# Transposes of window-attention probabilities with 113 instead of 128 stationary columns

### What is the reference?

```python
q, k, v = (qkv[0], qkv[1], qkv[2])
attn = jnp.einsum('bhnd,bhmd->bhnm', q, k) * scale
...
attn = attn + bias[None]
...
attn = attn.reshape(B, nW, h, N, N) + mask[None, :, None]
attn = jax.nn.softmax(attn.reshape(B * nW, h, N, N), axis=-1)
out = jnp.einsum('bhnm,bhmd->bhnd', attn, v).transpose(0, 2, 1, 3).reshape(B * nW, N, C)
out = out @ proj_w.T + proj_b
```

### Which lines change?

The transposes read only the first 113 of the 128 columns of their block and write 113 partitions of PSUM. The copies to `prob_t` take 113 partitions, and the value product contracts over 113 partitions of `v` and `prob_t`.

```diff
-QUERIES = 64 + N
+QUERIES = KEYS = 64 + N
...
             def copy_prob_t_0(n):
                 act.wait_ge(pt_mm[1], n + 1)
-                act.activation(prob_t[:, 0:2, :, :, :].rearrange("p g n e k -> p (g n e) k"),
-                               two_banks("transposes_0").rearrange("p g (n k) -> p (g n) k", k=64)[:, :, 0:N],
+                act.activation(prob_t[0:KEYS, 0:2, :, :, :].rearrange("p g n e k -> p (g n e) k"),
+                               two_banks("transposes_0")[0:KEYS].rearrange("p g (n k) -> p (g n) k", k=64)[:, :, 0:N],
                                ACT.Copy).then_inc(pt_ready[0], 1)
...
             def copy_prob_t_1(n):
                 act.wait_ge(pt_mm[3], n + 1)
-                act.activation(prob_t[:, 2:4, :, :, :].rearrange("p g n e k -> p (g n e) k"),
-                               two_banks("transposes_1").rearrange("p g (n k) -> p (g n) k", k=64)[:, :, 0:N],
+                act.activation(prob_t[0:KEYS, 2:4, :, :, :].rearrange("p g n e k -> p (g n e) k"),
+                               two_banks("transposes_1")[0:KEYS].rearrange("p g (n k) -> p (g n) k", k=64)[:, :, 0:N],
                                ACT.Copy).then_inc(pt_ready[1], 1)
...
                 for p in range(PAIRS):
                     m = (g * PAIRS + p) * 2
-                    ins = pe.transpose(to[:, p * 128:p * 128 + QUERIES],
-                                       prob[0:QUERIES, n % 2, m:m + 2, :].rearrange("q e k -> q (e k)"),
+                    ins = pe.transpose(to[0:KEYS, p * 128:p * 128 + QUERIES],
+                                       prob[0:QUERIES, n % 2, m:m + 2, :].rearrange("q e k -> q (e k)")[:, 0:KEYS],
                                        ident[0:QUERIES, 0:QUERIES])
...
-                        ins = pe.matmul(bank("prob_by_v")[32 * g:32 * g + 32, w * N:(w + 1) * N], v[:, n % VS, w, 32 * g:32 * g + 32],
-                                        prob_t[:, g, w // 2, w % 2, :], start=True, stop=True, tile_position=(0, 32 * g))
+                        ins = pe.matmul(bank("prob_by_v")[32 * g:32 * g + 32, w * N:(w + 1) * N], v[0:KEYS, n % VS, w, 32 * g:32 * g + 32],
+                                        prob_t[0:KEYS, g, w // 2, w % 2, :], start=True, stop=True, tile_position=(0, 32 * g))
```

### What does the profiler show before the change?

The page is one execution under the profiler, slowest core; times in us unless marked ns, Lnnn a source line. Parts: engine busy times, 40 slices in busy tenths (PEclk is TensorE's granted clock), DMA queues, the critical chain, the costliest instruction groups (busy, mean ns, idle before and its releaser), DMA issues.

```text
span 507.4 us, 15827 instructions; the slowest of 8 cores (504.9 to 507.4 us)
## 1 busy us (share of the span) xinstructions
PE 480.9 (95%) x6888; PEld 356.9 (70%) x6888; DVE 462.5 (91%) x679; ACT 457.0 (90%) x750; POOL 312.2 (62%) x208
## 2 busy tenths in 40 slices
PE   6967899999999999999999999999999999999886
PEld 6655677777777777777777777777777777777653
DVE  6899999999999999999999999999999999986621
ACT  3425999999999999999999999999999999999974
POOL 4136677767766676667666676667666676665530
PEclk9695999999999999999999999999999999999999
DMA  7350121222211221222211221222211220000000
GB/s 177 108 187 5 60 93 62 79 79 80 77 44 55 79 92 63 80 79 78 79 34 62 81 93 62 78 79 79 73 33 70 80 92 1 19 19 18 17 17 33
DMA packets 18692, 34.21 MB, mean 67 GB/s; under 512 B 1803, under 2 KB 16830, under 8 KB 18622
## 3 DMA queue, kind: packets, MB, share of 16 engines
q1 hardware_dynamic: 18622, 33.19, 19.8%
HBM read 26.68 MB, written 6.43 MB: 65 GB/s over the span
## 4 chain that ended last, share of the span: by engine, by line
PE 59%; DVE 16%; ACT 14%; POOL 4%; issue 4%; DMA 1%; SPq 0%; POOLq 0%; ACTq 0%; DVEq 0%
PE ps_all L924 5%; ACT L539 5%; PE ps_all L972 5%; PE ps_all L978 4%; DVE acc L661 4%; PE ps_all L890 4%; ACT prob_t L490 3%; PE ps_all L903 3%; PE ps_all L899 3%; PE ps_all L1026 3%; PE ps_all L982 3%; PE ps_all L986 3%; PE ps_all L1037 3%; ACT prob_t L484 3%; PE ps_all L1030 3%
## 5 line engine op out<-in xcount | busy, mean ns | idle before, releaser
L661 DVE SCALAR_TENSOR_TENSOR acc<-x_in,columns_sb,acc 128x392 f32<-128x392 f32 (+1 forms) x192 | 134.7, 702 | 1.5
L361 POOL TENSOR_TENSOR prob<-soft,inv_den 128x784 f32<-128x784 f32 x32 | 56.6, 1770 | 75.8 <-DVE inv_den L745 75.8
L345 POOL TENSOR_TENSOR y_r<-y,y_r 128x392 fp32r<-128x392 f32 x32 | 33.5, 1047 | 75.3 <-ACT y_r L447 75.3
L890 PEld LDWEIGHTS ps_all<-late_sb,prob 113*128 113x128 f32 x512 | 53.5, 143 | 19.9 <-issue 6.7
L890 PE MATMUL ps_all<-late_sb,prob 113*128 113x113 f32 x512 | 63.4, 268 | 3.1 <-POOL prob L366 1.8
L366 POOL TENSOR_TENSOR prob<-soft,inv_den 128x784 f32<-128x784 f32 x32 | 55.4, 1731 | 13.8 <-DVE inv_den L755 13.8
L349 POOL TENSOR_TENSOR soft<-soft,neg_max 128x784 f32<-128x784 f32 x32 | 57.9, 1810 | 4.0 <-DVE neg_max L729 4.0
L724 DVE TENSOR_TENSOR soft<-ps_all,table 128x1568 f32<-128x1568 f32 x32 | 57.3, 1790 | 1.9 <-PE ps_all L880 1.8
L354 POOL TENSOR_TENSOR soft<-soft,neg_max 128x784 f32<-128x784 f32 x32 | 57.9, 1808 | 0.0
L371 POOL TENSOR_TENSOR z_r<-z,z_r 128x392 fp32r<-128x392 f32 x32 | 42.4, 1324 | 10.6 <-ACT z_r L512 10.6
L542 ACT ACT_TABLE_LOAD x32 | 41.1, 1283 | 0.6
(11 more groups left out here) (147 smaller groups left out, 1324.6 us busy)
## 6 DMA issues: line engine op xcount, KB each, us to landing
x_in<-in_x SPq DMA_DIRECT2D x28, 756.0 KB, 5.4
out_y<-y_out SPq DMA_DIRECT2D x32, 196.0 KB, 1.9
x_in<-in_x SPq DMA_DIRECT2D x4, 924.0 KB, 6.0
late_sb<-in_late SPq DMA_DIRECT2D x1, 640.0 KB, 5.0
qkv_centre_sb<-in_qkv_centre SPq DMA_DIRECT2D x1, 256.0 KB, 7.6
wmask<-in_win_mask SPq DMA_DIRECT2D x1, 196.0 KB, 11.6
bias_q<-rel_rows SPq DMA_DIRECT2D x7, 10.7 KB
bias_q<-bias_q SPq DMA_DIRECT2D x1, 75.0 KB
```

Source lines behind the costliest of these rows:

```text
L361: pool.tensor_tensor(prob[:, n % 2, 0 * ROWS_H:1 * ROWS_H, 0:N], half_of_soft(n, 0), per_row(inv_den, 0), ALU.mult).then_inc(prob_ready[0], 1)
L661: return dve.scalar_tensor_tensor(out=sums, in0=src(dy, dx), scalar=scale, in1=sums, op0=ALU.mult, op1=ALU.add)
L890: ins = pe.transpose(to[:, p * 128:p * 128 + QUERIES], prob[0:QUERIES, n % 2, m:m + 2, :].rearrange("q e k -> q (e k)"), ident[0:QUERIES, ...
```

### How fast was the old version?

| what | us |
|---|---|
| measured, median of 3 runs | 508.49 |
| span of the profiled execution, slowest core | 507.4 |
| TensorE, products (PE) | 480.9 busy (95%) |
| TensorE, weight loads (PEld), overlap with PE | 356.9 busy (70%) |
| VectorE (DVE) | 462.5 busy (91%) |
| ScalarE (ACT) | 457.0 busy (90%) |
| GpSimd (POOL) | 312.2 busy (62%) |
| transposes (L890): products, weight loads | 63.4, 53.5 busy |
| value product (L972): products, weight loads | 30.1, 25.7 busy |

### What was predicted before the run?

The prediction took a chain mostly through TensorE, 14.26 us a strip, as the bound. Shorter first loads save 0.2 us, copies and value product nothing: 508.49 - 0.2 = 508.3 us, range 507.1 to 509.8.

### Did it help?

Change in run time: +0.24%.

| what | before | after |
|---|---|---|
| measured, median | 508.99 us | 510.0 us |
| ratio after to before, 95% interval | | 1.0024 (1.0015 to 1.0033) |
| span of the profiled execution, slowest core | 507.4 us | 508.2 us |
| TensorE products / weight loads, busy | 480.9 / 356.9 us | 485.2 / 364.0 us |
| DVE / ACT / POOL, busy | 462.5 / 457.0 / 312.2 us | 462.5 / 456.9 / 312.2 us |

The kernel became 0.24% slower: by the ratio, 1.2 us, and by the medians of the table, which are over all executions, 1.0 us. `fc1_1` (L999) is the product of the perceptron that waits for ScalarE's second copy, once in each of the 32 strips.

A forecast was written before the change was run, and what follows sets the result against it.

The forecast's parts named there:

- the load is hidden under the streaming: Transposes: a load, 53 ns with 128 columns or 47 ns with 113, fits under the previous transpose's 95 ns of streaming.
- The forecast gain of 0.2 us: First load of each half: about 6 ns saved, 0.4 us at most over 32 strips, only half on the chain.
- The rival to the slower side: Transposes' loads: 113 columns lose a 128-column fast path, 36 ns more each; 517.7 or 510.8 us; slower side 0.13.
- only the half ahead of the scores is on the chain: Eight transposes (groups 0 and 1) are on the chain; the other eight run beside ScalarE and are not.
- the copies and the value product save nothing: Copies keep 784 elements per partition, no saving; the value product streams the same columns with 113 rows, nothing.

### Why was the prediction wrong?

**The main cause.** The change gave the f32 transposes an odd number of stationary columns, and both odd widths that were tried load slowly. The transposes of the first half (groups 0 and 1, ahead of the scores) then start every 99 ns instead of 97, ScalarE's first copy behind them starts later, and a strip takes 19 ns more. With 113 columns a load takes 178 ns and with 127 columns 190 ns; with 96, 114, 116, 120 and 128 columns it takes 127, 135, 135, 138 and 141 ns. With 114 columns in place of 113 (and the copies and the value product on 114 partitions) the kernel took the time of the kernel before (509.09 us, ratio 1.0003, 0.9993 to 1.0013), against a ratio of 1.0024 (1.0015 to 1.0033), 1.2 us slower, with 113.

**The step that failed: the load is hidden under the streaming, 53 ns with 128 columns and 47 ns with 113.** It took the rate of 0.42 ns a column from the value product's loads of 32 columns (64 in 0.85 us), and took it to hold for any width. For the transposes it holds only at even widths: 14 ns more from 96 to 128 columns. At odd widths a column costs twice that, 12 ns for the 14 columns from 113 to 127, and the load stops fitting under the 97 ns from one transpose to the next: with 113 columns they start every 99 ns, with 127 every 111 ns. Before the change the load was hidden, as forecast: with 96 columns, a load 14 ns shorter, the pitch stayed 97 ns.

The Trainium skill, "TensorE: Matmul & The Clock Gate", section "LDWEIGHTS (loading the stationary operand)", gives the columns divided by 1.2 as the ns of a load, 0.83 ns a column. What a further column costs at the odd widths here agrees with it (0.86 ns, from 113 to 127), and at the even ones it is about half (0.44 ns, from 96 to 128); a whole load lasts longer, 178 ns for 113 columns where that formula would make 94 ns, an estimate. The same page, in "Weight-path perf modes — Fast Weight Load (FWL) and DoubleRow", has a quicker load come on when there are 128 weights and the type is not FP32; in these runs f32 transposes load quickly at 96, 114, 116, 120 and 128 columns, so neither condition bounds what was measured here. Whether the quick load of these runs is that one, no run shows.

**The forecast gain of 0.2 us, from a shorter first load ahead of the scores, was too large as well.** That load runs under the product before it. With 96 columns, whose load is shorter, the half ahead of the scores took the same 868 ns as with 128.

**The rival to the slower side had the right size of load and the wrong price.** It said that 128 columns might load in a quick way that 113 lose, at 177 ns a load by the line through 32 and 49 columns; 178 ns were measured. That only 128 columns are quick was not the condition: 114 and 96 are quick too. Its prices were 9.2 us if every load on the chain were exposed by 36 ns, and 2.3 us if one load in each half were. The first load of the first half runs under the product before it, so nothing of it shows; the other transposes of that half each pay the 2 to 3 ns by which the load outlasts the streaming, about 20 ns a strip. The one load that is exposed whole, the first behind the scores, costs 36 ns in a half that is off the path. All that is slower got a chance of 0.13, though the profile before already spoke for this rival: ordinary f32 products showed 190 ns for a load of 128 columns, and the transposes 141 ns, so their load was a special one.

**That only the half ahead of the scores is on the chain was right.** With 113 columns in the second half (groups 2 and 3) alone the kernel took 508.92 us (ratio 1.000, 0.999 to 1.001): that half took 53 ns more, and TensorE's wait for ScalarE's copy behind it shrank by 52 ns. With 113 columns in the first half alone it took 510.01 us (ratio 1.0022, 1.0011 to 1.0034).

**That the copies and the value product save nothing was right.** With the transposes back at 128 columns and these two left on 113 partitions the kernel took 509.03 us (ratio 1.0002, 0.9992 to 1.0011).

**Size.** From the first to the last of the perceptron's products that wait for ScalarE's second copy, the slower loads add 0.53 us (437.89 instead of 437.36 us, mean of 8 cores), 17 ns for each of 31 strips. In the two profiled executions that is nearly all of the difference: a core's whole span is 0.58 us longer (506.98 instead of 506.40 us, mean of 8 cores). The measured difference is 1.2 us (0.8 to 1.7), and over all cores and executions of the comparison the mean spans are 506.85 and 505.88 us, 1.0 us apart. Cores with the same mean granted clock differ by 0.6 us at 0.983 (505.82 and 505.21 us), and by 0.9 us at 0.980 and at 0.976, so a lower clock is not the reason for most of the rest (mean clocks 0.9786 and 0.9794). Some 0.6 us is thus accounted for, about half of what was measured. The rest comes and goes with the first half's width too, as the kernel with a slow first half alone has it (mean span 506.87 us) and the one with 114 columns has not (505.91 us), but by what way is open: no profiled execution shows it.

The forecast started from 508.49 us, the median of 3 executions of the kernel before; over 14 it is 508.99 us. So 0.5 us of the distance between the 508.3 us forecast and the 510.0 us measured is not the change's.

### What carries over to other kernels?

Look at the measured duration of a weight load by shape before trimming a stationary operand: if the same width is quicker in one place than in another (141 against 190 ns here), the quick form has a condition that a trim can break. For f32 transposes keep the number of stationary columns even, or measure the load where it is not; 114 columns, one of them padding, were 43 ns quicker to load than 113. And where streaming hides the load, a narrower stationary operand brings nothing even when it loads faster: 96 columns left the time where it was.

### What did the runs show of the hardware?

- The load of an f32 transpose depends on whether the number of stationary columns is even: 96, 114, 116, 120, 128 columns take 127, 135, 135, 138, 141 ns (0.44 ns a column), 113 and 127 take 178 and 190 ns (0.86 ns a column). Ordinary f32 products' loads lie on the slow line at an even width too: 190 ns for 128 columns. Whether other odd widths, even widths below 96 or other data types behave so was not tried.
- Between 113 and 128 rows the load is the same: both take 141 ns with 128 columns.
- The moving side of an f32 transpose costs 0.84 ns a column (a pitch of 97 ns with 113 and 109 ns with 128 moving columns) while the load is quick. With slow loads and 113 moving columns the pitch is 99 and 111 ns, as if the longer of streaming and load set it.
- The first load behind the scores' products was not hidden: of its extra 37 ns, 36 ns showed in the start of the next transpose, while the first load behind a product of the perceptron cost nothing.
